# Two 16-head attentions: where the sums are inverted, and where the values and the second scores stand in their engines' queues

### What does this kernel compute?

```python
def attention(q, k, v, mask):
    scores = jnp.einsum('bhqd,bhkd->bhqk', q, k) / jnp.sqrt(jnp.float32(HD))
    scores = scores * mask - 10000.0 * (1.0 - mask)
    probs = jax.nn.softmax(scores, axis=-1)
    return jnp.einsum('bhqk,bhkd->bhqd', probs, v)
```

### Which lines change?

In VectorE's queue the values' bias addition goes ahead of the first group's scores (and, in the second attention, ahead of the queries). A group's sums are inverted after the maxima of the group two later, no more in the middle of them. Its normalization follows in the middle of the group three later. The mask's computation moves: in the first attention ahead of the queries, in the second to behind the first attention. In TensorE's queue the second group's scores go ahead of transposes that they followed, and the fourth slice goes ahead of the third group's scores. ScalarE copies that slice out one step earlier.

```diff
@@ pe_attention
             slice_part(0)
             slice_part(1)
+            scores(1, range(HPG // 2))
             transposes(0, 0)
-            scores(1, range(HPG // 2))
             transposes(0, 1)
+            scores(1, range(HPG // 2, HPG))
             transposes(0, 2)
-            scores(1, range(HPG // 2, HPG))
             slice_part(2)
             transposes(0, 3)
+            slice_part(3)
             scores(2)
-            slice_part(3)
             for g in range(1, NG):
@@ act_attention
             exps(1, 1)
+            slice_out(3)
             exps(1, 2)
-            slice_out(3)
             exps(1, 3)
@@ dve_attention
-            def scored(g, result=None):
+            def scored(g):
                 masked(g, 0)
                 for j in range(1, HPG):
                     masked(g, j)
                     largest(g, j - 1)
-                    if j == 2 and result is not None:
-                        inverted(result)
+                    if j == 1 and g >= 3:
+                        normed(g - 3)
                 largest(g, HPG - 1)
-                if result is not None:
-                    normed(result)
+                if g >= 2:
+                    inverted(g - 2)
@@
-            v.wait_ge(S("mask_sub"), a + 1)
-            scored(0)
             if a == 0:
                 dve_values(v, 0)
-            scored(1)
-            for g in range(1, NG):
-                if g + 1 < NG:
-                    scored(g + 1, g - 1)
-                else:
-                    inverted(g - 1)
-                    normed(g - 1)
-            inverted(NG - 1)
-            normed(NG - 1)
+            v.wait_ge(S("mask_sub"), a + 1)
+            for g in range(NG):
+                scored(g)
+            normed(NG - 3)
+            for g in range(NG - 2, NG):
+                inverted(g)
+                normed(g)
@@ dve_layer1
+            dve_mask(v, 0)
             dve_queries(v, 0)
-            dve_mask(v, 0)
             v.wait_ge(S("vb_set"), 2)
             dve_attention(v, 0)
+            dve_mask(v, 1)
             v.wait_ge(S("x_biased"), 1)
             dve_norm(v, "c", residual(v, "ao"))
             dve_norm_out(v, "c", 'b_ln2_s', 'b_ln2_b')
+            dve_values(v, 1)
             dve_queries(v, 1)
-            dve_values(v, 1)
-            dve_mask(v, 1)
             dve_attention(v, 1)
```

### What does the profiler show before the change?

How to read it: one execution, slowest core, us unless ns; L and a number is a source line. 1 busy time by engine, 2 the same in 40 slices (tenths; PEclk the granted TensorE clock), 3 DMA queues, 4 the chain that set the end, 5 groups by cost and what they waited for, 6 DMA issues and landing times.

```text
span 468.5 us, 6953 instructions; the slowest of 8 cores (465.9 to 468.5 us)
## 1 busy us (share of the span) xinstructions
PE 402.6 (86%) x2546; PEld 334.6 (71%) x2546; DVE 214.2 (46%) x519; ACT 201.0 (43%) x474; POOL 170.7 (36%) x198
## 2 busy tenths in 40 slices
PE   3698497974869987799889999979999998899986
PEld 2487497873747856577667889867898987776665
DVE  3339745446355148451223555643455544144340
ACT  2324012731576317662304655624555542146513
POOL 3613614580331344212214556534477652010000
PEclk9999558998898989889999999999999999999999
DMA  7940108325101103002919400008000000000000
GB/s 191 326 151 1 46 0 268 137 49 199 45 1 45 69 7 129 2 2 101 304 38 316 185 2 0 2 1 292 0 2 1 1 1 1 0 0 1 2 0 13
DMA packets 7077, 34.34 MB, mean 73 GB/s; under 512 B 802, under 2 KB 2180, under 8 KB 4996
## 3 DMA queue, kind: packets, MB, share of 16 engines
q1 hardware_dynamic: 7044, 33.90, 22.0%
HBM read 33.76 MB, written 0.13 MB: 72 GB/s over the span
## 4 chain that ended last, share of the span: by engine, by line
PE 63%; DVE 14%; issue 11%; POOL 5%; ACT 3%; DMA 2%; SPq 1%; POOLq 0%; ACTq 0%; DVEq 0%
PE ps L1381 6%; PE ps L385 6%; PE ps L1361 5%; PE ps L1390 5%; PE ps L394 4%; PE ps L1343 4%; PE ps L566 4%; PE ps L1372 3%; DVE z_a L817 3%; PE ps L362 2%; PE ps L580 2%; POOL w_lo L552 2%; DMA z_s<-wkv_dram 2%; PE ps L1618 2%; PE ps L1710 2%
## 5 line engine op out<-in xcount | busy, mean ns | idle before, releaser
L552 POOL TENSOR_TENSOR w_lo<-z_s,w_hi 128x512 fp32r<-128x512 f32 x32 | 42.5, 1331 | 26.5 <-ACT w_hi L544 25.1
L1547 POOL TENSOR_TENSOR z_a<-z_a,z_w 128x512 f32<-128x512 f32 x32 | 33.2, 1039 | 50.0 <-DVE z_w L1490 48.9
L1428 ACT ACTIVATE z_a<-ps,z_w 128x257 f32<-128x257 f32 x64 | 29.9, 472 | 20.3 <-DVE z_w L1482 20.3
L1381 PE MATMUL ps<-z_a,kv_zone 128*128 128x256 f32 x128 | 34.6, 392 | 1.8 <-DVE w_lo L1502 1.6
L1437 ACT ACTIVATE z_a<-ps 128x512 f32<-128x512 f32 x32 | 19.1, 598 | 34.5 <-PE ps L1372 34.5
L1361 PE MATMUL ps<-kv_zone,z_w 128*128 128x257 f32 x128 | 33.2, 382 | 0.2
L1500 DVE TENSOR_SCALAR w_hi<-ps,cols 128x256 fp32r<-128x256 f32 x32 | 15.5, 484 | 35.1 <-PE ps L1390 34.5
L1381 PEld LDWEIGHTS ps<-z_a,kv_zone 128*128 128x128 f32 x128 | 21.8, 189 | 10.4 <-ACT z_a L1437 8.7
L1081 ACT ACTIVATE z_a<-z_a 128x256 f32<-128x256 f32 x64 | 28.4, 506 | 1.7 <-DVE z_a L1166 1.7
L1157 DVE SCALAR_TENSOR_TENSOR ps<-ps,z_a 128x512 f32<-128x512 f32 x32 | 21.4, 692 | 15.0 <-PE ps L975 15.0
L362 PE MATMUL ps<-ctxT,ident 128*128 128x256 f32 x110 | 27.8, 393 | 0.0
(11 more groups left out here) (241 smaller groups left out, 1026.3 us busy)
## 6 DMA issues: line engine op xcount, KB each, us to landing
z_s<-wkv_dram SPq DMA_DIRECT2D x16, 512.0 KB, 5.4
z_a<-w_dram SPq DMA_DIRECT2D x2, 1024.0 KB, 13.3
z_w<-w_dram SPq DMA_DIRECT2D x2, 1024.0 KB, 8.1
z_s<-wq_dram SPq DMA_DIRECT2D x1, 2048.0 KB, 9.7
z_a<-wo_dram SPq DMA_DIRECT2D x1, 2048.0 KB, 12.1
z_a<-wq_dram SPq DMA_DIRECT2D x1, 2048.0 KB, 9.8
z_w<-wo_dram SPq DMA_DIRECT2D x1, 2048.0 KB, 16.3
z_a<-fc_dram SPq DMA_DIRECT2D x2, 1024.0 KB, 20.2
```

The source lines that it names most:

```text
L552: g.tensor_tensor(w_lo[:, c], src, w_hi[:, c].bitcast(F32), ALU.subtract).then_inc(S("kv_lo"), 1)
L1381: m = pe.matmul(ps[:, 6, 0:T], vh[a][:, kc, h * D2:(h + 1) * D2], prT[h % 2][:, kc, :], start=(kc == 0), stop=(kc == 1))
L1428: m = s.activation(pr[h % 2][:, q, :], ps[:, 2 * (h % 2) + q, 0:KEYS], ACT.Exp, bias=small["neg"][h % 2][:, q:q + 1], accum_out=small["sum ...
L1547: g.tensor_tensor(part, part, wide(small["inv"][h % 2], 2, [P, TC, T]), ALU.mult).then_inc(S("l2_norm"), 1)
```

### What were the times without the change?

| | before |
|---|---|
| time, median of 3 runs | 472.55 us (470.34 to 473.31) |
| the profiled execution's own time | 470.43 us |
| its span (slowest core; all cores 465.9 to 468.5) | 468.5 us |
| TensorE matmul busy | 402.6 us (86%) |
| VectorE busy | 214.2 us (46%) |
| ScalarE busy | 201.0 us (43%) |
| GpSimd busy | 170.7 us (36%) |
| the chain that ended last | PE 63%, DVE 14%, issue 11%, POOL 5%, ACT 3% |

### Did it help?

The edit saved 3.4% of the run time.

The changed kernel takes 456.24 us in the median. Its ratio to the kernel before is 0.9656, with a 95% interval of 0.9595 to 0.9718: 3.4% faster. The profiled executions give 455.44 us against 470.43, and their spans 453.6 against 468.5, which is 14.9 us less. In some executions of any of these kernels the cores of one die run at a lower granted clock and take some per cent longer; times and ratios here leave those out.

What follows compares the result with a forecast made beforehand. TensorE's in-order queue was taken to bound the kernel. About 11 us from the first attention and some 5.5 from the second were summed to about 16, less 1 for new waits at the spreads, giving 457.5 us (452 to 464).

Steps and rivals of the forecast that it cites:

- The values ahead of the first scores: Start of the first attention: values done before the first scores, removing 6.07 us idle and 1.3 us slow clock.
- TensorE's new order: Second scores ahead of the transposes let VectorE run groups 0 and 1 back to back; the fourth slice also moves earlier.
- smaller waits of the start: First attention, up to the end of the fourth slice: about 1.5 us of smaller waits go.
- the fourth slice's place: Second attention: this slice's earlier place and the loop together gain some 5.5 us.
- the 9 us that I had counted: First attention: second slice, second scores and fourth slice end about 9 us earlier (6.07 idle, 1.3 clock, about 1.5 waits).
- The late inversions: Loop of each attention: inverting after the group removes VectorE's 2.77 us and TensorE's 1.85 us waits.
- New waits at the spreads: Spreads: the inversion comes a whole group later and GpSimd's widening may stand behind a split, costing 1 us.
- my way to the other side: Six loops: late inversion holds each context back 3 us; with a colder clock 476 us; slower by over 1%: 0.03.
- The mask: Its computation leaves the second attention's start, where VectorE waited anyway, for 0 us.
- the 3 us of the loop: Loop of the first attention: some 3 us more gained, with its clock.
- 5.5 us for the second attention: Second attention, whose values are early already: gains only the fourth slice's place and the loop, some 5.5 us.

### Why was the prediction right, and which of its terms was not?

I had predicted 457.5 us (452 to 464); it came to 456.24, ratio 0.9656. The main cause is that the change takes two kinds of waiting out of TensorE's in-order queue. The first is the 6.07 us for the values in the first attention, with the slow matmuls behind it. The second is the 1.85 us ahead of the fourth group's scores in each attention: they wait until VectorE has read the third group's, and VectorE stood still for 2.77 us in the middle of it, waiting for the first group's sums. Moving the values in the first attention and the inversions and normalizations in both, with TensorE's queue left as it was, gave 456.54 us (ratio 0.9662, 0.9632 to 0.9692), all that the whole change gives.

- **The values ahead of the first scores: right.** I had counted 6.07 us of idle time and 1.3 us of slow clock. Moving the values alone took the first attention from 52.66 to 45.28 us, 7.4 us, and the kernel to 463.58 us. With the values left late and the wait filled by other matmuls, the slice ran in 1.44 us in place of 2.94.
- **TensorE's new order: the term that failed.** I had counted smaller waits of the start, 1.5 us, in the first attention and the fourth slice's place, some 2.5 us, in the second, and added both to the inversions' gain. Alone, the order gave 0.8 and 1.6 us. On top of the other two parts it gave nothing in the second attention (41.19 against 41.49 us, which lies within the spread of the cores), and the first became 0.5 us longer (42.40 against 41.86). Cutting each attention where the third scores and the fourth slice are both through shows the step (medians of eight cores, us):

  | kernel | first attention: start, rest | second attention: start, rest |
  |---|---|---|
  | before | 23.60, 29.04 | 16.67, 28.63 |
  | values first and late inversions, old order in TensorE's queue | 16.22, 25.64 | 16.66, 24.83 |
  | the whole change | 14.49, 27.91 | 14.62, 26.32 |

  The start gained the 9 us that I had counted, 1.7 of them by the order. But the rest gained 1.1 us where I had added 3, and where the inversions gave 3.4 with the old order. In the second attention the order gave 2.0 us at the start and took 1.5 in the rest. The slice of 1.9 us covers a wait of TensorE either ahead of the third scores (1.47 us) or ahead of the fourth (1.05 us), and I had counted it as covering both. The 1.05 us that the new order leaves are followed by slow matmuls on seven of eight cores, which costs them 1.5 us against the core that kept its clock (42.40 against 40.88). The whole change differs from the second row by the mask's moves and the second attention's earlier values too; no run holds these apart from the order.
- **The late inversions: right in mechanism, somewhat small in size.** I had 3 us an attention. They gave 3.4 us in the first (45.28 to 41.86, values first in both) and 4.1 in the second (45.29 to 41.16, alone). A shorter wait for the sums isn't enough: with the values first, TensorE's order changed and the inversions left in place, VectorE's wait for the sums was down to 0.62 us, yet the normalization ahead of the next group waited 3.43 us, and TensorE still waited 1.85 us. The two moves in `scored` weren't tried one without the other, so how the gain splits between them stays open.
- **New waits at the spreads, 1 us: none.** TensorE waited 0.27 to 0.29 us there, and 0.76 us at the last one of the second attention, before as well as after. No `context` waited for a normalization either, so my way to the other side, a late inversion that holds the contexts back by 3 us each, didn't occur.
- **The mask: an oversight.** I had looked at the second attention only, and taken its move for 0 us there; no run moves it alone. In the first it now stands ahead of the queries and waits for its load. On core 4 the first scores then waited 1.67 us, on core 2, one of the two slowest, 0.17 us; in the other six cores nothing.

The sum has a slip of its own. The 6.07, 1.3 and 1.5 us of the start and the 3 us of the loop are 11.9 us, which I had put down as 11; with 5.5 us for the second attention and 1 us off that makes 16.4 us, and I had forecast 15. The attentions gained 10.3 and 4.1 us. TensorE's order had been counted for some 4 us and gave nothing, or took 0.5 us; the inversions had been counted 1.5 us too low, and the 1 us for waits at the spreads didn't come. That the time came out so near is in part luck: these misses partly cancel, the slip took off another 1.4 us, and the medians of the two kernels lie 16.3 us apart where their profiled executions' spans lie 14.9 apart.

On the clock, in the kernel before TensorE ran at 0.54 of its full rate right behind the 6.07 us of waiting, and at 0.62 behind the 1.85 us, from the windows view of the slowest core (the granted clock is the third number from the end):

```profile
116.70:120.40 3.70, 2.95 (x13) 2.66 (x13) 0.00 (x1) 0.68 (x2) 0.58 (x1) 0.54 0.00 0
139.70:144.20 4.50, 4.42 (x31) 3.89 (x32) 1.85 (x4) 0.98 (x3) 0.34 (x1) 0.62 0.34 117
```

Matmuls there are in part at 1.2 GHz in place of 2.4: 16 records of score matmuls took up to 2.09 us against 1.15. The Trainium skill, in "TensorE: Matmul & The Clock Gate", Part 1, says that a gate lets through half or all of the clock's pulses, by how busy the array was of late, and that the number of slow matmuls differs from run to run of one kernel. This case's traces agree on the two levels: the granted clock was 0.50 over the 4.8 us behind the 1.85 us of waiting in the second attention with the values first, TensorE's order changed and the inversions left in place, and 1.00 over the whole first attention with the values first and the inversions late. The number of slow matmuls they show to differ between the cores of one execution: behind the same 6.07 us, eight records of the second scores took 1.13 us on some cores and 2.08 on others.

### What carries over to other kernels?

Follow each wait of the bounding engine to the instruction that ends it. If the engine that runs it had been free earlier, moving that instruction up in its in-order queue can be worth the whole wait, and the slow matmuls behind it as well; here it was (6.07 us and 1.3). A helper's step whose input comes late from the bounding engine belongs behind the work which that engine waits for, not in its middle; here that was worth 3.4 us in one attention and 4.1 in the other. A piece of filler work stands in one place of the queue, and here it covered only one wait of two: before counting its gain, name the wait that it covered where it stood.

### What did the runs show of the hardware that was not expected?

- The cost of one idle stretch is spread widely. Behind the same 6.07 us the first attention took 52.6 to 52.7 us on six cores of the kernel before, 54.1 on one and 56.3 on another. Since the slowest core counts, a wait can cost more than its median shows. With the values first, all eight cores lay within 45.26 to 45.31 us, although 16 records of the fourth scores, behind the remaining 1.85 us, took anything from 1.41 to 1.94 us among them.
- A wait of only 1.05 us was followed by slow matmuls on seven of eight cores of the first attention (16 score records in 1.57 us on core 2 and up to 2.09 us, against 1.15 on core 4, which had the same wait; the granted clock of core 2 was 0.64 over the 4.7 us from there). With TensorE's old order and the late inversions, where the waits are 1.47, 0.19 and 0.83 us in another succession, no core had any there (granted clock 1.00 on all eight). The length of a wait alone doesn't tell; what decides between these two wasn't isolated.
- A 4-byte matmul of 128x256 written once with start and stop left two records: 26 written, 52 recorded in 11.4 us, 0.22 us for a record and 0.44 for each one written. A filling has to be sized by that.
